# Moving the transposed-x1 tiles, statistics and normalisation around the end of an attention loop

### What is the reference?

```python
q = einsum('bsh,he->bse', x, w_q);  k, v = split(einsum('bsh,he->bse', x, w_kv), 2)
probs = softmax(where(causal, einsum('bqgpd,bkgd->bgqpk', q, k) * SCALE, -inf))
ctx = einsum('bgqpk,bkgd->bqgpd', probs, v)
x1 = layernorm(x + ctx @ w_dense)
# ternary_quant(w): clip(round(w / mean|w|), -1, 1) * mean|w|
hidden = silu(x1 @ wu.T) * (x1 @ wg.T)
out = layernorm(x1 + hidden @ wd.T)
```

### What does the change do?

The four early x1 tiles get one slot and bank each: tiles 0 and 1 in slot 12 (banks K and OUT), tile 2 in slot 13, tile 3 in slot 14; before, they all used bank K, two in slot 12 and two in slot 13. The statistics of batches 0 and 1 are taken two row tiles at a time in slots 7, 8, 11 and 14; batch 0 is normalised in slots 9, 10 and 11, batch 1 behind the loop. Up and gate of block 0 move from slot 15 to behind the context product that follows the loop. Ternary pieces 0 and 1 stay with slot 12, 2 and 3 with slot 15, and 4 to 7 behind the loop, their loads following. The batch 1 transposes are taken in two pairs, one ahead of up(2) and one behind gate(3). In every group, ScalarE's rounding of V now stands ahead of the rounding of the transposed probabilities.

```diff
-        x1_starts, x1_ends = {12: 0, 13: 2}, {12: 1, 13: 3}
-        stats_slots, norm_slots = {9: 0, 13: 1}, {10: (0, (0, 1)), 11: (0, (2, 3)), 14: (1, (0, 1)), 15: (1, (2, 3))}
-        tern_slots = {11: (0, 1), 12: (2,), 13: (3,), 14: (4, 5), 15: (6, 7)}
+        x1_slots = {12: (0, 1), 13: (2,), 14: (3,)}
+        stats_slots = {7: (0, (0, 1)), 8: (0, (2, 3)), 11: (1, (0, 1)), 14: (1, (2, 3))}
+        aggregate_slots = {8: 0, 14: 1}
+        norm_slots = {9: (0, (0,)), 10: (0, (1, 2)), 11: (0, (3,))}
+        tern_slots = {12: (0, 1), 15: (2, 3)}
...
-            return k, slice(b * S, (b + 1) * S), K_BANK if m < N_EARLY else X1_BANKS[m % 2]
+            return k, slice(b * S, (b + 1) * S), (K_BANK, OUT_BANK, K_BANK, K_BANK)[m] if m < N_EARLY else X1_BANKS[m % 2]
...
-            tern_loads = {11: (3, 4), 12: (5,), 13: (6,), 14: (7,)}
+            tern_loads = {12: (3, 4), 15: (5, 6)}
...
+            sp.wait_ge(tern_done, 2 * ET - FRAW)
+            load_ffn(2 * ET - 1, 2 * ET - 1)
...
+            for m in (4, 5):
+                compare_below(m % 2, 0, m, m)
             pt_low(G * N - 1, 1)
+            for m in (6, 7):
+                compare_below(m % 2, 0, m, m)
             batch_one_over_std(2)
...
# ScalarE, every slot
+                    if h == 1:
+                        act.wait_ge(v_ready, g * B + b + 1)
+                        copy(v_hi[:], ps[:, V_BANK, :]).then_inc(v_hi_done, 1)
+                    if n or g > 0:
+                        pt_high((g * N + n - 1) // 2, (n - 1) % 2)
...
-                    if h == 1:
-                        act.wait_ge(v_ready, g * B + b + 1)
-                        copy(v_hi[:], ps[:, V_BANK, :]).then_inc(v_hi_done, 1)
-                    if g > G - 2 and n in x1_ends:
-                        x1_high(x1_ends[n])
+                    if g > G - 2:
+                        for m in x1_slots.get(n, ()):
+                            x1_high(m)
...
# ScalarE, behind the loop
+            ctx_evacuate(G * N - 2, B - 1, HPG - 2)
+            pt_high(G * N // 2 - 1, 1)
             silu(0, 0)
             hidden_high(0, 0)
-            ctx_evacuate(G * N - 2, B - 1, HPG - 2)
-            pt_high(G * N // 2 - 1, 1)
             silu(0, 1)
             hidden_high(0, 1)
-            for m in range(N_EARLY, 2 * KT):
+            for m in (KT, KT + 1):
                 x1_high(m)
             silu(0, 2)
             ctx_evacuate(G * N - 1, B - 1, HPG - 1)
             hidden_high(0, 2)
             silu(0, 3)
+            for m in (KT + 2, KT + 3):
+                x1_high(m)
             hidden_high(0, 3)
...
# VectorE, behind the loop
             add_out(G * N - QT, B - 2, 3, tile_banks(3))
+            batch_normalise(1, 1)
+            ctx_low(G * N - 2, B - 1, HPG - 2)
+            hidden(0, 0)
+            hidden_low(0, 0)
+            first_ternary(4)
+            first_ternary(5)
+            hidden(0, 1)
+            hidden_low(0, 1)
+            for m in (KT, KT + 1):
+                x1_low(m)
+            first_ternary(6)
+            first_ternary(7)
             dve.wait_ge(out_added, START + G * N - QT)
             batch_stats(2)
-            hidden(0, 0)
-            hidden_low(0, 0)
             batch_aggregate(2)
-            ctx_low(G * N - 2, B - 1, HPG - 2)
-            hidden(0, 1)
-            hidden_low(0, 1)
-            for m in range(N_EARLY, 2 * KT):
-                x1_low(m)
-            batch_normalise(2, 2)
             hidden(0, 2)
             ctx_low(G * N - 1, B - 1, HPG - 1)
             hidden_low(0, 2)
+            for m in (KT + 2, KT + 3):
+                x1_low(m)
+            batch_normalise(2, 2)
             hidden(0, 3)
             hidden_low(0, 3)
...
# TensorE
-                    if g > G - 2 and n in x1_starts:
-                        pe.wait_ge(k_split, G * B)
-                        pe.wait_ge(x1t_split, x1_starts[n])
-                        x1_transpose(x1_starts[n])
...
-                        if g > G - 2:
-
-                            pe.wait_ge(x1t_split, KT)
-                            pe.wait_ge(tern_done, 2)
-                            up(0)
-                            gate(0)
+
+                    def turn_x1():
+                        for m in x1_slots[n]:
+                            if m >= 2:
+                                pe.wait_ge(x1t_split, m)
+                            x1_transpose(m)
+                    if g > G - 2 and n == min(x1_slots):
+                        pe.wait_ge(k_split, G * B)
+                        turn_x1()
...
-                    if g > G - 2 and n in x1_ends:
-                        pe.wait_ge(x1t_split, x1_ends[n])
-                        x1_transpose(x1_ends[n])
+                    if g > G - 2 and n in x1_slots and n > min(x1_slots):
+                        turn_x1()
...
             pv(G * N - 2, 0, G * B)
+            pe.wait_ge(x1t_split, KT)
+            pe.wait_ge(tern_done, 2)
+            up(0)
+            gate(0)
             pe.wait_ge(tern_done, 4)
             pe.wait_ge(masked, START + G * N * 4)
             up(1)
             gate(1)
             pe.wait_ge(out_added, START + G * N - QT)
-            for m in range(N_EARLY, 2 * KT):
+            for m in (KT, KT + 1):
                 x1_transpose(m)
...
             up(3)
             gate(3)
+            for m in (KT + 2, KT + 3):
+                x1_transpose(m)
```

More of the change, by code:

```diff
@@ L528, in early_ffn @@
                     compare_below(m % 2, 0, m, m)
-                if n in stats_slots:
-                    batch_one_over_std(stats_slots[n])
+                if n in aggregate_slots:
+                    batch_one_over_std(aggregate_slots[n])
             for g in range(G):
@@ L663, in _ @@
                                 next_k(g, b)
-                    if n >= 2:
+                    if n >= 2 or g > 0:
                         ctx_evacuate(g * N + n - 2, done_b, done_h)
[L666 to L674, removed]
-                    if g > G - 2 and n in x1_starts:
-                        x1_high(x1_starts[n])
+                    if h == 1:
[3 more added lines that the diff above has]
+                        pt_high((g * N + n - 1) // 2, (n - 1) % 2)
                     if h == 0:
@@ L832, in early_ffn @@
                 if n in stats_slots:
-                    dve.wait_ge(out_added, START + (G - 1) * N + (stats_slots[n] + 1) * QT)
-                    batch_stats(stats_slots[n])
+                    batch, tiles = stats_slots[n]
+                    dve.wait_ge(out_added, START + (G - 1) * N + batch * QT + tiles[-1] + 1)
+                    batch_stats(batch, tiles)
                 if n in norm_slots:
@@ L839, in early_ffn @@
                         normalise(batch, t)
-                if n in stats_slots:
-                    batch_aggregate(stats_slots[n])
+                if n in aggregate_slots:
+                    batch_aggregate(aggregate_slots[n])
                 for m in tern_slots.get(n, ()):
@@ L962, in _ @@
                     if g > G - 2:
-                        for at in (x1_starts, x1_ends):
-                            if n in at:
-                                x1_low(at[n])
+                        for m in x1_slots.get(n, ()):
+                            x1_low(m)
                         early_ffn(n)
```

### What does the profiler show before the change?

One profiled execution on the slowest core, in us unless ns is written; L12 is line 12 of the kernel. 1 busy time (PEld: TensorE's weight loads), 2 busy tenths in 40 slices (PEclk: granted clock), 3 DMA queues, 4 the chain that ended last, 5 costly groups with the idle time before them and its releaser, 6 DMA issues.

```text
span 1100.5 us, 15833 instructions
## 1 busy us (share of the span) xinstructions
PE 1058.9 (96%) x5078; PEld 896.0 (81%) x5078; DVE 765.9 (70%) x2125; ACT 449.1 (41%) x1066; POOL 416.6 (38%) x304
## 2 busy tenths in 40 slices
PE   8799999999999999999999996979999999999997
PEld 6678888888888888888888885868887888788885
DVE  6778777777778777777779797864655345445656
ACT  4545454554555545555444534322222222222220
POOL 6685455363355353436335234440232022213101
PEclk9989999999999999999999999989999999999999
DMA  7766654555544555544453433311011011001022
GB/s 250 222 211 198 214 165 139 178 167 166 184 145 152 166 171 158 178 148 153 149 158 120 121 127 117 109 60 40 1 58 48 10 38 43 33 24 52 10 76 76
DMA packets 72306, 132.95 MB, mean 121 GB/s; under 512 B 7728, under 2 KB 40496, under 8 KB 72240
## 3 DMA queue, kind: packets, MB, share of 16 engines
q1 hardware_dynamic: 65328, 119.57, 34.6%
q10 hardware_dynamic: 6912, 12.59, 3.7%
HBM read 85.98 MB, written 46.14 MB: 120 GB/s over the span
## 4 chain that ended last, share of the span: by engine, by line
PE 87%; DVE 5%; POOL 2%; ACT 2%; issue 2%; DMA 1%; SPq 0%; POOLq 0%; DVEq 0%; ACTq 0%
PE ps L1098 64%; PE ps L1320 10%; PE ps L1133 10%; POOL raw L521 1%; DVE probs L867 1%; PE ps L1176 1%; DMA fraw<-in_w_down 1%; POOL pt_lo L497 1%; PE ps L1206 1%; ACT probs L643 1%; PE ps L1273 1%; DVE stats L762 1%; DVE turned L878 1%; ACT pt_hi L596 0%; PE ps L1151 0%
## 5 line engine op out<-in xcount | busy, mean ns | idle before, releaser
L497 POOL TENSOR_TENSOR pt_lo<-pt_lo,pt_hi 128x512 fp32r<-128x512 f32 (+1 forms) x128 | 199.5, 1580 | 365.5 <-ACT pt_hi L596 365.5
L643 ACT ACTIVATE probs<-probs,negmax 128x128 f32<-128x128 f32 (+3 forms) x256 | 140.9, 551 | 251.0 <-DVE negmax L919 251.0
L521 POOL TENSOR_SCALAR raw<-fraw,nthr 128x512 f32<-128x512 f32 x48 | 78.6, 1644 | 212.6 <-DMA fraw<-in_w_gate 128.5
L1098 PE MATMUL ps<-xt_hi,wa_hi 128*128 128x512 f32 x384 | 150.6, 392 | 0.0
L1098 PE MATMUL ps<-xt_lo,wa_hi 128*128 128x512 f32 x384 | 150.6, 392 | 0.0
L1098 PE MATMUL ps<-xt_hi,wa_lo 128*128 128x512 f32 x384 | 150.6, 392 | 0.0
L878 DVE STREAM_TRANSPOSE turned<-probs 128x256 f32<-128x256 f32 (+1 forms) x384 | 136.1, 380 | 2.2
L914 DVE CUSTOM_DVE_ANT_0 probs<-ps,mask 128x256 f32<-128x256 f32 (+2 forms) x192 | 105.1, 553 | 3.8 <-PE ps L1098 1.0
L867 DVE TENSOR_SCALAR probs<-probs,rinv 128x128 f32<-128x128 f32 (+3 forms) x256 | 104.7, 430 | 0.0
L1098 PE MATMUL ps<-kt,qt_hi 128*128 128x256 f32 (+2 forms) x384 | 103.4, 358 | 0.0
L1098 PE MATMUL ps<-wd_hi,mid_hi 128*128 128x512 f32 x256 | 101.8, 398 | 0.0
(11 more groups left out here) (134 smaller groups left out, 2342.7 us busy)
## 6 DMA issues: line engine op xcount, KB each, us to landing
aside<-turned SPq DMA_DIRECT2D x64, 640.0 KB, 3.0
pt_lo<-aside SPq DMA_DIRECT2D x256, 160.0 KB, 3.1
resid<-in_x_t SPq DMA_DIRECT2D x16, 256.0 KB, 6.7
raw<-in_w_q SPq DMA_DIRECT2D x16, 256.0 KB, 4.1
fraw<-in_w_up ACTq DMA_DIRECT2D x16, 256.0 KB, 3.7
raw<-in_w_dense SPq DMA_DIRECT2D x16, 256.0 KB, 4.0
resid<-in_x SPq DMA_DIRECT2D x4, 1024.0 KB, 7.3
fraw<-in_w_gate ACTq DMA_DIRECT2D x16, 256.0 KB, 2.8
```

The lines of the kernel that those rows point to most:

```text
L497: nc.gpsimd.tensor_tensor(to, to.bitcast(F32), in_quarters(pt_hi[:, :], lo, hi).bitcast(F32), ALU.subtract).then_inc(pt_split, 1)
L521: nc.gpsimd.tensor_scalar(below[m % len(below)], fraw[:, m % FRAW, :], nthr[:, which:which + 1], None, ALU.is_lt).then_inc(below_done, 1)
L643: nc.scalar.activation(t, t, ACT.Exp, bias=negmax[:, n % 2, i:i + 1], scale=SCALE, accum_out=rowsum[:, n % 2, i:i + 1]).then_inc(exp_done, 1)
L1098: last = mm(bank_ap, w, v, start=n == 0, stop=n == len(terms) - 1)
```

### How fast was the old version?

| | |
|---|---|
| median of 3 runs | 1103.0 us (1102.06 to 1103.12) |
| profiled execution, own time | 1102.48 us |
| its span in the trace | 1100.5 us |
| TensorE busy | 1058.9 us (96%) |
| VectorE busy | 765.9 us (70%) |
| ScalarE busy | 449.1 us (41%) |
| GpSimd busy | 416.6 us (38%) |
| mean granted TensorE clock | 0.984 of full speed |

### What was expected?

TensorE sets the pace, with VectorE the new limit around the loop's end: 18.7 us of stops less 9 us of new waits gives 9.7 us, plus some 2 us of clock, about 12 us off: 1091 us, range 1085 to 1098.

### What happened to the run time?

Change in run time: -1.2%.

The changed kernel takes 1089.86 us (median of 4 runs, 1087.92 to 1090.29) against 1103.04 us before (median of 4): ratio 0.9878, 95% interval 0.9865 to 0.9891, or 13.2 us less. The profiled execution took 1087.92 us, with a span of 1086.0 us; it is the fastest of the four.

A forecast was written before the change was run, and what follows sets the result against it.

The forecast's parts named there:

- The stops and their sum: End of the attention loop and behind it: TensorE's waits for VectorE, 18.7 us in all, were the time to gain.
- 9 us of new waits: Around the loop's end: waits of TensorE expected to arise from VectorE's series, 9 us, taken off the 18.7 us.
- 2 us of clock: Busy stretches beside the removed stops: some 2 us regained from the fallen granted clock.
- new waits of 1.5 us in slots 13 and 14: Loop slots 13 and 14: TensorE would newly wait about 1.5 us.
- 1.5 at the last context products: Last context products: TensorE would newly wait 1.5 us.
- 4 at x1 and up(2): At x1 and up(2): TensorE would newly wait 4 us.
- 2 at the third output tile: Third out tile: TensorE would newly wait 2 us.
- The V rounding "should be free": V rounded ahead of the probabilities: no cost expected, since the probability split has microseconds of slack.
- What fills the stop behind the loop: Behind the loop: up and gate of block 0 give TensorE work; no separate size given.
- The cost of a normalise behind the loop: Head of VectorE's tail: four normalises of batch 1, priced at 1.17 us each on average.
- the late ternary work: VectorE's tail: ternary compares in series with splits and sums, 0.67 to 1.1 us each; weight pieces 5 to 7 loaded later.
- The way to 1105 us: Rival: VectorE's serial tail, slow normalises and late weight loads cost some 20 us of new waits; slower had chance 0.05.

### Why was the prediction right, and which of its steps were not?

**The main cause.** The kernel went from 1103.04 to 1089.86 us because TensorE, which sets its pace, stops less where the attention loop ends: from 640 to 760 us it waited 18.7 us before and 9.3 us after, each time for VectorE. Three reorderings carry the gain. With only these three made to the kernel before the ratio was 0.988, that of the whole change (0.9878): V rounded ahead of the probabilities, the four early x1 tiles in free banks one slot apart, and the four late x1 tiles in two pairs. Alone they gave ratios of 0.9988, 0.9971 and 0.994, or 1.6, 3.7 and 6.5 us by the medians. What is left, statistics in other slots, batch 1 normalised behind the loop, later ternary pieces and up(0) behind the loop, moved 3 us from the slots of heads 12 to 14 to the part behind, and gained no time on balance.

**The stops and their sum: right.** The prediction took the 18.7 us of stops as the sum to be had, set 9 us of new waits against them and counted 2 us of clock. The trace after has 9.3 us of waits, and from the scores of head 12 to the first down tile it is 103.88 - 92.02 = 11.9 us shorter, which is 9.4 us of waits and 2.5 us of clock and the like (for the same work TensorE was busy 85.16 us there before and 82.60 us after). The forecast of 12 us (1091 us) holds for this part.

**Where the new waits fall: partly wrong.** The prediction had new waits of 1.5 us in slots 13 and 14, 1.5 at the last context products, 4 at x1 and up(2), and 2 at the third output tile. Measured were 4.0, 0.7, 3.8 and 0.8 us. The slots were the term sized too small, by 2.5 us, and the other three were too large by 2.2 us together, so that the sum of 9 us met 9.3 us is in part luck. The wait of 4.0 us is for the query split of head 14. VectorE has less to do there than before (busy 28.63 us from head 12 to 15, 34.31 us before), but that split stands in its list behind two tile splits and ternary pieces 0 and 1, and among these it was idle for 2.4 us, for ScalarE and GpSimd (timeline of VectorE after):

```profile
666.02 1.29 DVE L731 TENSOR_TENSOR xt_lo<-ps,xt_hi 128x512 fp32r<-128x512 f32 x2 [0.99 <-ACT xt_hi L630]
668.33 1.09 DVE L802 SCALAR_TENSOR_TENSOR wk_hi<-fraw,thr,raw 128x512 fp32r<-128x512 f32 x1 [1.01 <-POOL raw L525]
669.85 0.75 DVE L802 SCALAR_TENSOR_TENSOR wk_lo<-fraw,thr,raw 128x512 fp32r<-128x512 f32 x1 [0.43 <-POOL raw L525]
...
675.47 0.69 DVE L731 TENSOR_TENSOR qt_lo<-ps,qt_hi 128x512 fp32r<-128x512 f32 x1
```

Moving the early tiles alone shows the same: it took only 3.7 us off, though the waits that it removes are 8.7 us, since 4.2 us came back at query splits and 2.2 us at up(0).

**The V rounding "should be free": wrong, it gains.** The prediction put it at nothing, since the split of the probabilities has time to spare. In the first slots of the kernel ScalarE stood 3.75 us at the transfer of the first probabilities with V behind it, and VectorE waited 3.80 us for V. With that move alone the kernel took 1100.89 us against 1102.45 us (ratio 0.9988, 0.9979 to 0.9997), and in every kernel with it head 12 starts 1.4 to 2.8 us earlier than in the kernels without it. Its 1.3 us by the ratio are of the size of the 1.2 us by which the 12 us fell short of 13.2 us.

**What fills the stop behind the loop: credited too narrowly.** The prediction gave it to up and gate of block 0, moved behind the loop. With these left in the loop and only the late tiles taken in pairs, the stop of 7.78 us was 1.9 us and the kernel took 1095.91 us: TensorE no longer stands at the third tile of two banks while up(2), a context product and up(3) are ready. With up and gate moved and the tiles in one row, the stop was 6.5 us. In the changed kernel the pairs and the early tiles are worth less than alone: with the late tiles back in one row the ratio was 0.9899, with the early tiles back in one bank 0.9896, each about 2 us above the 0.9878 of the whole change, with overlapping intervals. The rest of the change stands in for them. For the early tiles the runs show how: with one normalise and two ternary pieces out of slot 11, the first of their two stops was 2.0 us instead of 4.92 us. For the late tiles it stays open which of the moves does it.

**The cost of a normalise behind the loop: wrong, but it did little harm.** The prediction priced it at 1.17 us, the mean of all normalises in the trace before. The four at the head of VectorE's tail took 1.91 us together (timeline of VectorE after):

```profile
705.95 1.91 DVE L785 TENSOR_SCALAR resid<-resid,mv,rstd 128x512 f32<-128x512 f32 x4
...
710.34 0.69 DVE L854 TENSOR_TENSOR raw<-ps,probs 128x512 f32<-128x512 f32 x1 [1.88 <-ACT probs L636]
711.71 1.14 DVE L731 TENSOR_TENSOR mid_lo<-raw,mid_hi 128x512 fp32r<-128x512 f32 x1 [0.68 <-ACT mid_hi L642]
712.78 1.17 DVE L802 SCALAR_TENSOR_TENSOR wv_hi<-fraw,thr,raw 128x512 fp32r<-128x512 f32 x1
713.88 0.74 DVE L802 SCALAR_TENSOR_TENSOR wv_lo<-fraw,thr,raw 128x512 fp32r<-128x512 f32 x1
```

They ran while GpSimd stood idle, between its compares (timeline of GpSimd after; the three compares end at 705.76 us):

```profile
701.09 4.67 POOL L525 TENSOR_SCALAR raw<-fraw,nthr 128x512 f32<-128x512 f32 x3
707.70 1.59 POOL L525 TENSOR_SCALAR raw<-fraw,nthr 128x512 f32<-128x512 f32 x1 [1.93 <-DMA fraw<-in_w_gate]
```

In the loop of the kernel before, two normalises took 2.87 us from 644.65 us on, beside an operation of GpSimd that ran from 643.96 to 647.24 us. The Trainium skill, in "SBUF — State Buffer", section "Who interferes with whom", says that a tensor_scalar of VectorE can take the port pair that it shares with GpSimd, and that one then blocks the other for a whole instruction. The trace agrees: one normalise took from 0.53 us where GpSimd was idle to 2.18 us in the loop of the kernel before.

The wait of 3.8 us that remained at up(2) ends with ternary piece 5, whose split ended at 714.62 us, in the late ternary work that the prediction had named. The pieces stand in VectorE's list behind the first hidden block, and there it was idle for 1.88 and 0.68 us, until ScalarE had done its part. The way to 1105 us that the prediction feared, some 20 us of new waits in VectorE's serial tail, did not come: behind the loop the waits after are 0.7, 3.8 and 0.8 us.

### What carries over to other kernels?

When the busiest engine stops at the same slower engine in several places, a stop removed isn't worth its length: part of it moves to the next place where the slower engine is late (of 8.7 us of bank waits, 3.7 us came off). So price a change by the slower engine's list, and test the parts alone and taken out. First look for a ring of buffers at which the fast engine stands while independent work is ready behind it; splitting that row in two, alone, was worth 6.5 us here and moved no work between engines. And look at the first turns of a loop apart from its steady ones, where an operation whose data are there can stand behind a transfer.

### What did the runs show of the hardware?

The price of a stop of TensorE isn't fixed. With the V rounding alone the waits from 640 to 760 us were 18.3 us, against 18.7 us before, but the part from head 12 to the first down tile took 106.30 instead of 103.88 us. In the first 4 us after each of its two long stops in the loop TensorE had a granted clock of 0.50 (the level of 1.2 GHz), and 0.75 and 0.78 in the next 4 us; in the kernel before it was 0.60 and 0.57, and then 1.00 both times (the level of 2.4 GHz). A start that was 2.4 us earlier was spent on that in the profiled execution. It isn't so in every run: over the 11 runs of this kernel the mean granted clock was 0.983 in the four slowest (1102.38 to 1103.32 us, the profiled one among them) and 0.985 to 0.986 in the four fastest (1099.62 to 1100.57 us). The Trainium skill, in "TensorE: Matmul & The Clock Gate", section "Part 1: The HAM clock gate (the "warmup" mystery)", says that the number of matmuls at the lower clock varies from run to run of one kernel, there at the start of a kernel. The clocks of these 11 runs agree that it varies, though only one execution of each kernel has a trace that shows where.
